# Attention keys made inside the product-key experts' loop, queries alone in the stage ahead of the attention

**Profile.** How to read it: one execution, slowest core, us unless ns; L and a number is a source line. 1 busy time by engine, 2 the same in 40 slices (tenths; PEclk the granted TensorE clock), 3 DMA queues, 4 the chain that set the end, 5 groups by cost and what they waited for, 6 DMA issues and landing times. The chain is left out here.

```text
span 1854.6 us, 34622 instructions
## 1 busy us (share of the span) xinstructions
PE 1505.8 (81%) x11492; PEld 1001.0 (54%) x11492; DVE 1305.0 (70%) x2912; ACT 862.6 (47%) x1383; POOL 327.4 (18%) x594
## 2 busy tenths in 40 slices
PE   4577999998665888888788878886999499999990
PEld 2233367776553455555455545555655377777770
DVE  7889677556585999999899989995461133333336
ACT  5300211110155899989899988991211122222220
POOL 0000000000144311111011101110037433333330
PEclk9698999998877899999899989998799799999995
DMA  3110298000235999999999999993122499999987
GB/s 113 70 67 0 63 307 20 1 1 1 72 81 128 156 181 178 183 188 180 167 166 189 185 156 184 176 175 48 43 74 98 139 295 298 296 299 299 297 262 235
DMA packets 564558, 281.49 MB, mean 152 GB/s; under 512 B 469457, under 2 KB 540002, under 8 KB 563266
## 3 DMA queue, kind: packets, MB, share of 16 engines
q1 hardware_dynamic: 553138, 252.92, 64.1%
q0 software_dynamic: 8976, 24.65, 3.5%
q10 hardware_dynamic: 2304, 2.10, 0.3%
HBM read 120.48 MB, written 58.32 MB: 96 GB/s over the span
## 5 line engine op out<-in xcount | busy, mean ns | idle before, releaser
L1097 DVE TENSOR_SCALAR_CACHE_REDUCE c_scores<-c_psS,c_sq 128x1024 f32<-128x1024 f32 x256 | 313.5, 1278 | 35.7 <-PE c_psS L929 35.6
L1097 DVE TENSOR_SCALAR_CACHE_REDUCE ctxT<-c_psS,c_sq 128x1024 f32<-128x1024 f32 x256 | 314.1, 1279 | 6.0 <-PE c_psS L929 4.6
L929 PE MATMUL c_psS<-c_kh,c_qh 48*128 48x512 bf16 x1024 | 202.8, 399 | 119.4 <-DVE c_scores L1097 54.2
L1065 ACT ACTIVATE c_counts<-c_scores,c_row 128x2048 int16<-128x2048 f32 x128 | 255.5, 1996 | 27.8 <-DMA c_countsD<-c_counts 16.4
L1065 ACT ACTIVATE c_counts<-ctxT,c_row 128x2048 int16<-128x2048 f32 x128 | 255.4, 1996 | 15.1 <-DMA c_countsD<-c_counts 12.1
L954 PE MATMUL c_psO<-c_countsD,c_vh 128*32 128x128 f16 x3072 | 217.1, 221 | 0.0
L1653 DVE TENSOR_TENSOR d_b_hidden<-d_b_gate,d_psH 128x128 f32<-128x128 f32 x123 | 35.5, 289 | 237.0 <-ACT d_b_gate L1632 237.0
L954 PEld LDWEIGHTS c_psO<-c_countsD,c_vh 128*32 128x32 f16 x3072 | 186.1, 98 | 0.0
L1589 PE MATMUL d_psH<-d_colsT,d_wide 128*128 128x128 f32 x1476 | 185.2, 276 | 0.0
L1589 PEld LDWEIGHTS d_psH<-d_colsT,d_wide 128*128 128x128 f32 x1476 | 173.1, 188 | 0.7 <-ACT d_colsT L1624 0.4
L989 POOL TENSOR_SCALAR c_row<-c_row 128x1 f32<-128x1 f32 x256 | 73.4, 287 | 565.5 <-DVE c_scores L1097 293.1
(11 more groups left out here) (237 smaller groups left out, 2232.4 us busy)
## 6 DMA issues: line engine op xcount, KB each, us to landing
d_wide<-in_wide_d SPq DMA_DIRECT2D x123, 496.0 KB, 3.8
d_rows_in<-sorted_x SPq DMA_DIRECT2D x123, 130.0 KB, 4.4
sorted_x<-zeros SPq DMA_DIRECT2D x1, 15744.0 KB, 59.6
ctxT<-sorted_y SPq DMA_DIRECT2D x16, 512.0 KB, 5.2
c_qh<-c_qT SPq DMA_DIRECT2D x16, 384.0 KB, 5.0
d_rest<-in_rest_d SPq DMA_DIRECT2D x123, 48.0 KB, 3.7
c_qT<-c_staged SPq DMA_DIRECT2D x16, 256.0 KB, 2.9
c_kT<-c_staged SPq DMA_DIRECT2D x16, 256.0 KB, 3.2
```

The source lines that it names most:

```text
L929: nc.tensor.matmul(psS[:, half, r * BLK:(r + 1) * BLK], qh[rows, q, u, i * P:(i + 1) * P], kh[rows, q, u, half * BLK:(half + 1) * BLK], st ...
L1065: nc.scalar.activation(counts[:, j % RING, :], score_row(j), ACT.Exp, bias=row[:, j % RING, 2:3], scale=-1.0, accum_out=sums[:, q, place:p ...
L1097: nc.vector.tensor_scalar(score_row(j)[:, half * HALFW:(half + 1) * HALFW], psS[:, half, :], sq[:, q, 1, i, u:u + 1], None, ALU.mult, ALU. ...
```

**Old kernel.**

- time, median of 3 (lowest to highest): 1845.4 us (1841.91 to 1850.15)
- profiled execution: its own time, its span: 1856.33 us, 1854.6 us
- PE, DVE, ACT, POOL busy over the span: 81%, 70%, 47%, 18%
- granted TensorE clock, whole span: 0.925
- from 346 to 432 us (tiles with products): PE busy 86.00 of 86 us, DVE 51.11, POOL 0, clock 1.00
- from 432 to 488 us (tiles without products): PE busy 44.04 of 56 us, DVE 34.15, POOL 0, clock 0.88
- from 488 to 589 us (queries, keys, values): PE busy 63.60 of 101 us, DVE 72.94, ACT 49.95, POOL 46.66, clock 0.78
- from 589 to 1255 us (attention): PE busy 541.61 of 666 us, DVE 632.10, ACT 596.33, clock 0.96

**Task.**

```python
def _L0_ffn_ref(x, Wq, keys, e_down, e_up):        # product-key experts
    ...                                            # sims, top_k of both halves, top_k of the sums
    hidden = jnp.einsum('btd,bthkd->bthk', x, w_down)
    hidden = jax.nn.silu(hidden) * jax.nn.relu(final_scores)
    return jnp.einsum('bthk,bthkd->btd', hidden, w_up)

def _L1_xattn_ref(x, cond, Wq, bq, Wkv, bkv, Wp, bp):   # 16 heads of 16
    q = (x @ Wq + bq).reshape(1, B * N, H, hd)
    kv = (cond @ Wkv + bkv).reshape(1, -1, 2, H, hd)
    k, v = (kv[:, :, 0], kv[:, :, 1])
    ...
    q = _fq_sym(q * scale, axis=-1)    # s = max|.|/127, round(x/s)*s
    k = _fq_sym(k, axis=-1)
    v = _fq_sym(v, axis=2)
    attn = jax.nn.softmax(jnp.einsum('bhqd,bhkd->bhqk', q, k), axis=-1)
    attn = _fq_unsigned(attn, axis=-1)
    return jnp.einsum('bhqk,bhkd->bhqd', attn, v) ... @ Wp + bp

x = x + wkv(layernorm(x), ctx)                     # recurrence
x = x + _L0_ffn_ref(layernorm(x), ...)             # product-key experts
x = x + _L1_xattn_ref(layernorm(x), ctx, ...)      # keys and values from ctx alone
x = x + _L1_ffn_ref(layernorm(x), ...)             # shared and routed experts
```

**Modification.** The keys' work moves out of the stage ahead of the attention and into the loop over tiles of the product-key stage. Per tile, TensorE projects the keys into b_psR after the spread; VectorE adds the bias and quantises (scale_keys) ahead of the next one-hot tables; GpSimd splits into three parts; TensorE turns them after the up projection; ScalarE stores them and issues their DMA to DRAM. The stage ahead of the attention keeps the queries; the values' quantisation is spread over its first seven tiles; the first pair's keys are loaded at its start and the first half of its queries before its end, and the second half is waited for only at the attention's ninth score row.

```diff
+    keys_d = nc.dram_tensor("keys", (P, HEADS // 2, TOKENS), BF16, kind="Internal").ap()
+    g["keys_d"] = keys_d
+    k_identb = sb("k_identb", [P, P], BF16)
+    spare = rows[:, :, :, :].rearrange("p v j t -> p (v j t)")
+    k_hat = spare[:, 0:3 * DIM].rearrange("p (z h d) -> p z h d", z=3, h=HEADS)
+    k_parts = spare[:, 3 * DIM:5 * DIM].bitcast(BF16).rearrange("p (h d) -> p h d", h=HEADS)
+    k_int = spare[:, 5 * DIM:5 * DIM + P].bitcast(I16).rearrange("p (h d) -> p h d", h=HEADS)
+    k_scale = spare[:, 5 * DIM + P:5 * DIM + P + 3 * HEADS].rearrange("p (z h) -> p z h", z=3)
+    sent = packed[:, :, :, :].rearrange("p v i k -> p (v i k)")
+    wk = sent[:, 0:2 * DIM].rearrange("p (c n) -> p c n", c=CH)
+    k_staged = sent[:, 2 * DIM:6 * DIM].bitcast(BF16).rearrange("p (u a t) -> p u a t", u=2, t=P)
+    bk = xn[:, 2, :]
+    k_row = xn[:, 3, :].rearrange("p (h d) -> p h d", h=HEADS)
...
         def _(sp):
+            sp.dma_start(bk, g["bkv_d"][:, 0:DIM].to_broadcast([P, DIM])).then_inc(s["k_in"], 16)
...
                              scratch[v].rearrange("(j p t) k -> p j (t k)", p=P, t=TPG)).then_inc(s["rows_in"], 16)
+            sp.dma_start(wk, g["wkv_d"][:, 0:DIM].rearrange("(c p) n -> p c n", p=P)).then_inc(s["k_in"], 16)
...
+        @block.gpsimd
+        def _(pool):
+            nc.gpsimd.tensor_copy(k_identb[:, :], ident[:, :])
+            pool.wait_ge(s["rows_tr"], 3)
+            nc.gpsimd.memset(k_parts[:, :, :], 0.0).then_inc(s["k_consts"], 1)
+            pool.wait_ge(s["k_consts"], 1)
+            steps = 0
+            for i in range(TILES):
+                pool.wait_ge(s["k_scaled"], i + 1)
+                if i:
+                    pool.wait_ge(s["k_tr"], i)
+                for part in range(3):
+                    piece = k_parts[:, :, part * HD:(part + 1) * HD]
+                    copy = nc.gpsimd.tensor_copy(piece, k_hat[:, part, :, :])
+                    if part == 2:
+                        copy.then_inc(s["k_ready"], 1)
+                    else:
+                        copy.then_inc(s["k_split"], 1)
+                        pool.wait_ge(s["k_split"], steps + 1)
+                        nc.gpsimd.tensor_tensor(k_hat[:, part + 1, :, :], k_hat[:, part, :, :], piece, ALU.subtract).then_inc(s["k_split"], 1)
+                        pool.wait_ge(s["k_split"], steps + 2)
+                        steps += 2
+
...
 
+            def scale_keys(i):
+                dve.wait_ge(s["k_projected"], i + 1)
+                link(nc.vector.tensor_tensor(k_row[:, :, :].rearrange("p h d -> p (h d)"), psR[:, 0:DIM], bk, ALU.add))
+                link(nc.vector.tensor_reduce(k_scale[:, 0, :], k_row[:, :, :], AX.X, ALU.max, apply_absolute_value=True))
+                link(nc.vector.tensor_scalar(k_scale[:, 1, :], k_scale[:, 0, :], 1.0 / 127.0, 1e-8, ALU.mult, ALU.max))
+                link(nc.vector.reciprocal(k_scale[:, 2, :], k_scale[:, 1, :]))
+                link(nc.vector.tensor_tensor(k_int[:, :, :], k_row[:, :, :], k_scale[:, 2, :].unsqueeze(2).to_broadcast([P, HEADS, HD]), ALU.mult))
+                if i:
+                    dve.wait_ge(s["k_ready"], i)
+                nc.vector.tensor_tensor(k_hat[:, 0, :, :], k_int[:, :, :],
+                                        k_scale[:, 1, :].unsqueeze(2).to_broadcast([P, HEADS, HD]), ALU.mult).then_inc(s["k_scaled"], 1)
+
             hot_tables(0)
...
@@ -583,6 +646,7 @@
                                         ALU.mult).then_inc(s["hid_ready"], 1)
                 if i:
                     nc.vector.tensor_tensor(resid[:, i - 1, :], psO[:, 0:DIM], resid[:, i - 1, :], ALU.add).then_inc(s["added"], 1)
+                scale_keys(i)
                 if i + 1 < TILES:
...
         @block.scalar
         def _(act):
-            for n in range(PK_ROWS, BLKS * PK_ROWS):
+            for n in range(PK_ROWS, PK_ROWS + EARLY):
                 product_silu(act, (act0, act1), n)
+            for i in range(TILES):
+                for n in products_of(i):
+                    product_silu(act, (act0, act1), n)
+                act.wait_ge(s["k_tr"], i + 1)
+                if i >= 2:
+                    act.wait_ge(s[f"k_out{i % 2}"], i // 2 * 16)
+                nc.scalar.activation(k_staged[:, i % 2, :, :], psR[:, :].bitcast(BF16).rearrange("p (a t) -> p a t", t=P),
+                                     ACT.Copy).then_inc(s["k_stored"], 1)
+                act.wait_ge(s["k_stored"], i + 1)
+                act.dma_start(keys_d[:, :, i * P:(i + 1) * P], k_staged[:, i % 2, :, :]).then_inc(s[f"k_out{i % 2}"], 16)
+            for u in range(2):
+                act.wait_ge(s[f"k_out{u}"], TILES // 2 * 16)
...
-                if blk + 1 < BLKS:
-                    done = EARLY if blk == 0 else 0
-                    for r in range(done + (PK_ROWS - done) * (i % TPB) // TPB, done + (PK_ROWS - done) * (i % TPB + 1) // TPB):
-                        products(pe, blk + 1, r)
+                if i == 0:
+                    pe.wait_ge(s["groups_ready"], 3)
+                    pe.wait_ge(s["k_in"], 32)
+                    pe.wait_ge(s["k_consts"], 1)
+                else:
+                    pe.wait_ge(s["k_stored"], i)
+                for c in range(CH):
+                    last = nc.tensor.matmul(psR[:, 0:DIM], g["ctxT"][:, c, i * P:(i + 1) * P], wk[:, c, :], start=(c == 0), stop=(c == CH - 1))
+                last.then_inc(s["k_projected"], 1)
+                for n in products_of(i):
+                    products(pe, n // PK_ROWS, n % PK_ROWS)
                 pe.wait_ge(s["hid_ready"], i + 1)
                 if i:
                     pe.wait_ge(s["added"], i)
                 for r in range(PK_ROWS):
                     last = nc.tensor.matmul(psO[:, 0:DIM], hid[:, r, :], up[:, r, :], start=(r == 0), stop=(r == PK_ROWS - 1))
                 last.then_inc(s["out_done"], 1)
+                pe.wait_ge(s["k_ready"], i + 1)
+                for p in range(HEADS // 2):
+                    last = nc.tensor.transpose(psR[:, :].bitcast(BF16)[:, p * P:(p + 1) * P],
+                                               k_parts[:, 2 * p:2 * p + 2, :].rearrange("p h d -> p (h d)"), k_identb[:, :])
+                last.then_inc(s["k_tr"], 1)
...
+    def load_queries(sp, pair, r, tokens, ready):
+
+        src = qT_d[:, pair, tokens].rearrange("(u p) t -> p u t", u=2)[0:K3]
+        sp.dma_start(qh[PADDED * r:PADDED * r + K3, pair % 2, :, tokens], src).then_inc(s[ready], 16)
+
+    def load_keys(sp, pair, u, r):
+
+        src = kT_d[PADDED * u:PADDED * u + K3, pair, :].rearrange("p (half r t) -> p half r t", half=2, r=2)[:, :, r, :]
+        sp.dma_start(kh[PADDED * r:PADDED * r + K3, pair % 2, u, :].rearrange("p (half t) -> p half t", half=2), src).then_inc(s[f"q_in{pair % 2}"], 16)
+
...
         def _(sp):
-            sp.dma_start(wk[:, :, :], g["wkv_d"][:, 0:DIM].rearrange("(c p) n -> p c n", p=P)).then_inc(s["w_in"], 16)
             sp.dma_start(wq[:, :, :], g["wq_d"].rearrange("(c p) n -> p c n", p=P)).then_inc(s["w_in"], 16)
-            sp.dma_start(bq[:, 0:DIM], g["bq_d"].to_broadcast([P, DIM])).then_inc(s["w_in"], 16)
-            sp.dma_start(bq[:, DIM:], g["bkv_d"][:, 0:DIM].to_broadcast([P, DIM])).then_inc(s["w_in"], 16)
+            sp.dma_start(bq[:, :], g["bq_d"].to_broadcast([P, DIM])).then_inc(s["w_in"], 16)
             sp.dma_start(vT[:, :, :], g["values_d"].rearrange("(c p) t -> p c t", p=P)).then_inc(s["v_in"], 16)
             sp.dma_start(bp[:, :], g["bp_d"].to_broadcast([P, DIM])).then_inc(s["late_in"], 16)
             sp.dma_start(wp[:, :, :], g["wp_d"].rearrange("(c p) n -> p c n", p=P)).then_inc(s["late_in"], 16)
-            for n in range(2 * TILES):
+            for r in range(2):
+                for u in range(2):
+                    load_keys(sp, 0, u, r)
+            for n in range(TILES):
                 sp.wait_ge(s["rows_back"], n + 1)
-                sp.dma_start((qT_d, kT_d)[n % 2][:, :, n // 2 * P:(n // 2 + 1) * P], staged[:, n % STAGED, :, :]).then_inc(s[f"rows_out{n % STAGED}"], 16)
+                sp.dma_start(qT_d[:, :, n * P:(n + 1) * P], staged[:, n % STAGED, :, :]).then_inc(s[f"rows_out{n % STAGED}"], 16)
+                if n == TILES // 2 + STAGED - 1:
+                    for slot in range(STAGED):
+                        sp.wait_ge(s[f"rows_out{slot}"], TILES // 2 // STAGED * 16)
+                    for r in range(2):
+                        load_queries(sp, 0, r, slice(0, TOKENS // 2), "q_in0")
             for slot in range(STAGED):
-                sp.wait_ge(s[f"rows_out{slot}"], 2 * TILES // STAGED * 16)
+                sp.wait_ge(s[f"rows_out{slot}"], TILES // STAGED * 16)
+            for r in range(2):
+                load_queries(sp, 0, r, slice(TOKENS // 2, TOKENS), "q_late")
...
-            act.wait_ge(s["w_in"], 64)
+            act.wait_ge(s["w_in"], 32)
             nc.scalar.activation(wq[:, :, :], wq[:, :, :], ACT.Copy, scale=0.25).then_inc(s["w_scaled"], 1)
```

(135 more changed lines are left out.)

43 lines of the change are left out of this document (16 added, 27 removed).

**Outcome.** New time over old: 0.9948, so faster.

The changed kernel takes 1838.86 us, the median of 14 runs (1835.37 to 1840.88); the kernel before takes 1849.17 us beside it (14 runs, 1841.91 to 1851.47). The ratio is 0.9948, 95% interval [0.9938, 0.9958]: 10 us or 0.5% faster.

A forecast was written before the change was run, and what follows sets the result against it. It took TensorE to bound the loop's full tiles and a loop of waits, no engine full, the stage keys leave. Gains of 30 us less costs of 24 net 6 us: 1839 us, 1826 to 1854 us in 8 of 10 cases.

The forecast's parts named there:

- The direction and the size: Whole kernel: 30 us gained against 24 us paid, net 6 us faster; faster by over 0.5% had chance 0.42.
- Full tiles: Product-key loop, eight tiles full of products: all of the keys' projection and turning lengthens the loop, costing 12 us.
- Tiles with few or no products: Other eight loop tiles: projection fits TensorE's wait for VectorE; turning and VectorE's longer turn cost about 1 us each, 8 us.
- The rival: Loop: GpSimd's splitting and VectorE's tables hinder each other, 20 us more, 1859 us; slower by over 0.5% had chance 0.15.
- The clock in the last tiles: Last four loop tiles: a higher clock could add 3 to 5 us of gain.
- Behind the loop: Behind the last loop tile: the keys' turning, one store and its DMA delay the stage's end by 4 us.
- The start of both blocks: Start of the stage ahead of the attention: waits for fewer weights, 2 us gained; no loss forecast ahead of the loop.
- The stage: Stage ahead of the attention: first to last quantising falls from 69.6 to 52 us, and its drain shortens by 6 us.
- the drain: Last quantising to last store: three stores instead of 6 for the last three tiles, 13.9 to about 8 us, 6 us gained.
- the main term: Stage ahead of the attention, first to last quantising: 69.6 us becomes 52 us with the values' work, 17 us gained.
- The attention's start: Last store to first score row, 13.1 us: loses the loads of keys and queries, not barrier and GpSimd's preparation; 5 us gained.

**Why the prediction was right, and which of its terms were not.**

**The main cause.** The change gains 10 us because the keys' leaving wins more in the stage ahead of the attention than their coming costs the product-key loop, and because the first loads and the values' work were moved with them. The stage ahead of the attention was a loop of waits in which no engine was full. A tile passed from TensorE to VectorE, to ScalarE and back, and the keys doubled most stations. With the keys gone, a tile's period in the second half of the stage fell from 3.9 to 4.5 us to 2.5 to 2.6 us. Moving the keys alone, without the other parts of the change, cut the way from that stage's start to the first score row from 109.6 to 74.7 us. The price is paid in the product-key loop: with the keys' work left out of it the kernel took 1817.01 us instead of 1838.86, ratio 0.9825 [0.9796, 0.9854] to before against 0.9948 [0.9938, 0.9958]. So about 32 us are won and 23 us paid, either of them give or take 5 us. The early loads of the first pair's keys and queries are 4 to 5 us of what is won: without them the kernel took 1844.25 us, and the last store to the first score row 12.7 us instead of 7.6. The move alone, with the values quantised in one piece as well, is not measurably faster than before (1852.53 us, ratio 0.9996 [0.9977, 1.0016]).

**The direction and the size.** The prediction said that work moves from a stage with slack onto a full TensorE and that nearly as much is paid as is won: 30 us won, 24 paid, 1839 us. The measured time is 1838.86 us. That the predicted time agrees so well is partly chance: it set out from 1845.4 us for before, which is 1849.17 us over 14 runs, and forecast 6 us where 10 came. By trace both of its sums were too small, and the errors cancel in part: 38.9 us were won and 28.6 paid ahead of the first score row.

**Full tiles: right, and the size nearly so.** The prediction took 12 us for the eight tiles full of products. They cost 10.6 us, 1.3 us each: TensorE is busy in 144 of 144 us, and with one cast for GpSimd's five operations, or one addition for VectorE's six, the stretch stayed at 143.73 us. There TensorE's projection and turning are the price, and nothing else.

**Tiles with few or no products: the size was too small.** The prediction charged 1 us a tile for the turning and VectorE's longer turn, and left the hindrance between GpSimd and VectorE out of its sum. Tiles 0 to 3 cost 2.4 us each. TensorE waits there for VectorE's one-hot tables (1.59 us in a tile), as VectorE's row of work has grown by the keys' operations and by the hindrance of GpSimd. The last tiles cost only 1.3 us over three periods by trace, but the trace of before had a low clock there; against the 39.9 us that the unchanged loop took in another trace they cost 6.0. With one cast on GpSimd in place of its five operations these tiles fell from 15.2 to 13.9 us; with one addition on VectorE in place of six they fell to 13.35 us, though GpSimd still worked in full. Either is one execution, and the two savings cannot be added, as TensorE sets the tile once VectorE's row is shorter.

**The rival was half right.** It said that GpSimd's splitting and VectorE's table work hinder each other, and that TensorE waits 2 to 3 us a tile for the split keys. They do: GpSimd's cast takes 0.40 us with VectorE idle and 0.74 to 1.27 us beside the tables, a table takes 1.69 for 1.22 us. But TensorE hardly waits for the split keys; the hindrance reaches it by way of the tables, and taking most of GpSimd's work away saves 1.35 us a tile. The Trainium skill, page "SBUF — State Buffer", section "Who interferes with whom", states that a VectorE instruction with two SBUF inputs contends with a GpSimd instruction that reads SBUF, as both use one shared read port. The tables have two SBUF inputs, and both engines' durations grow together here, in agreement.

**The clock in the last tiles: there, but it cannot reach the end.** The prediction allowed 3 to 5 us from a higher clock. In the last tiles the granted clock went from 0.85 (433 to 478 us before) to 0.96, between the levels of 1.2 and 2.4 GHz. But a tile there takes 15.3 us whether its up projection takes 7.14 or 8.82 us: VectorE sets it. Before, the same stretch follows the clock: with the loop unchanged it took 44.6 us in one trace and 39.9 us in another. With VectorE relieved it does so again: with one cast on GpSimd a tile took 13.95 us where its up projection took 7.14, and 14.94 us where it took 8.83.

**Behind the loop: right.** Turning, store and DMA of the last keys were put at 4 us; the trace has 3.7.

**The start of both blocks: missed.** Ahead of the loop 3.4 us were lost that the prediction did not have. The keys' bias and other DMAs stand in the queue of the picks' rows, which TensorE now awaits 2.56 instead of 1.14 us, and its next transposes take 1.12 instead of 0.66 us. The slower transposes are the clock: it was granted at 0.50 while they ran (230.53 to 236.38 us), and at 1.00 in before (228.95 to 233.40 us). That is 1.4 us of the 3.4; the longer wait, in which TensorE is idle before the clock falls, is another 1.4. With no keys' work in the loop 4.8 us are lost there; why the rows land later was not separated. At the stage ahead of the attention the prediction had 2 us of gain from fewer weights to wait for; the stretch lost 0.9 us, since VectorE first waits 6.99 us for the values' DMA. The gain is there when the values are quantised in one piece at the eighth tile: from the stage's start to the first quantising it then takes 8.4 us for 13.0 in before. The 4.7 us that spreading wins later are gone with it: up to the first score row the spreading is a draw.

**The stage: wrong tile read, and the size too small.** The prediction took 69.6 us from first to last quantising and 52 us after it, 17 us of gain, and 6 us of gain from the drain. The row it took for the last tile was the 15th. The stretch fell from 73.5 to 43.55 us, 29.9 us, and the drain from 10.0 to 5.6 us, 4.4 us. Of the 12.9 us that the main term was too small, 3.9 are the misread row and 9 the estimate with its rounding: 52 us are 3.5 us a tile, the values' work included, and 2.9 came.

**The attention's start: right.** 5 us were expected, 5.4 came; the first score row now waits for GpSimd's scales and no longer for a DMA.

**What stays open.** Where half of the net gain lies. By trace the move alone brings the first score row 6.8 us earlier than before, and no earlier than in the trace of before with the values spread (1850.88 us, ratio 1.0011 [0.9991, 1.0031]), whose last loop tiles ran at a higher clock; in time neither gains. With the values spread on top of the move the kernel took 1844.25 us, in ten runs of 1840.42 to 1847.72 us; without, ten runs took 1846.59 to 1855.57 us. These 5 us by the ratios, 8.3 by the medians, are not ahead of the first score row, which comes 1.2 us later with the values spread. In the two traces they lie behind it: from the first to the last score row 649.8 us with the values spread and 657.2 with the values in one piece, at granted clocks of 0.97 and 0.96. Whether the values' place brings this about, and by what, no run shows. So it is shown that the keys' move pays for itself ahead of the attention and that the whole change gains 10 us; how much of them belongs to the spread values is open.

**What to carry to other kernels.**

Work taken out of a chain of waits can give back more than any one engine's busy time suggests: here a tile's period fell from about 4.1 to 2.55 us, where the keys' store, one of their stations, took 1.0. Work put onto a full engine costs that engine's time for it: 1.3 us a tile here, whatever the other engines did. Before moving work into a loop, ask tile by tile which engine is full: here the same work cost 1.3 us a tile where TensorE was full and 2.4 us where VectorE, seemingly with room, became the limit. Identify the last row of a stretch by counting rows, not by the end of a window. And time each part of a change alone: a stretch that a trace shows shorter (6.8 us here for the move alone) need not show in the time of the whole kernel.

**What the runs showed of the hardware.**

In the changed kernel GpSimd's small casts (128x256) take 0.40 us alone and up to 1.27 us beside VectorE's bf16 tables with two SBUF inputs, and these slow down from 1.22 to 1.69 us: the slowdown is mutual.

The granted TensorE clock in a stretch with short waits is not a property of the code alone. Two traces of the same loop differ by 4.6 us, with up projections of 7.14 us in one and 10.13 us in the other at the same tile. The part from the first score row to the end varies by 11.6 us over the eight traces (1248.3 to 1259.9 us), in code that is the same there but for the first pair's loads, and by 7.6 us between the two kernels that differ only in when the values are quantised; the first is more than the whole effect of the change.
